# One decoder layer on one core: the last head pass and the way into cross-attention in a new order

**Profile.** How to read it: one execution, slowest core, us unless ns; L and a number is a source line. 1 busy time by engine, 2 the same in 40 slices (tenths; PEclk the granted TensorE clock), 3 DMA queues, 4 the chain that set the end, 5 groups by cost and what they waited for, 6 DMA issues and landing times.

```text
span 686.0 us, 10990 instructions
## 1 busy us (share of the span) xinstructions
PE 641.8 (94%) x3293; PEld 446.4 (65%) x3294; DVE 557.7 (81%) x880; ACT 465.9 (68%) x1271; POOL 420.7 (61%) x372
## 2 busy tenths in 40 slices
PE   8889989999999999999999999999768998978996
PEld 4566767877778778787787777855544544447552
DVE  5878989998999999999899999953652977998347
ACT  5597877979779798797987978866623555722100
POOL 1578799899999989989989998871221000012003
PEclk9999999999999999999999999999989999999998
DMA  6865812532351351253244224230010000020003
GB/s 212 259 164 153 242 36 50 154 91 62 108 138 45 88 162 36 66 152 88 47 117 131 46 77 139 47 109 0 1 61 1 1 0 1 1 97 2 0 1 122
DMA packets 29611, 56.72 MB, mean 83 GB/s; under 512 B 4720, under 2 KB 4976, under 8 KB 29040
## 3 DMA queue, kind: packets, MB, share of 16 engines
q1 hardware_dynamic: 29552, 56.02, 28.8%
HBM read 32.93 MB, written 2.10 MB: 51 GB/s over the span
## 4 chain that ended last, share of the span: by engine, by line
PE 71%; DVE 9%; ACT 3%; issue 2%; POOL 2%; POOLq 0%; DVEq 0%; ACTq 0%
PE ps L1471 21%; PE ps L1526 16%; PE ps L1534 8%; PE ps L1486 7%; PE ps L1514 7%; PE ps L1496 4%; PE ps L1775 3%; DVE arena L1330 2%; ACT arena L989 1%; PE ps L1657 1%; DVE arena L1303 1%; DVE w_area L1311 1%; DVE late L1297 1%; DVE y L1251 1%; PE ps L1766 1%
## 5 line engine op out<-in xcount | busy, mean ns | idle before, releaser
L1105 DVE SCALAR_TENSOR_TENSOR arena<-ps,arena 128x512 f32<-128x512 f32 x288 | 212.6, 745 | 15.9 <-PE ps L1471 4.1
L1471 PE MATMUL ps<-x_hi,w_sb 128*128 128x512 f32 x384 | 171.5, 447 | 5.2 <-ACT arena L784 2.2
L1471 PE MATMUL ps<-x_lo,w_sb 128*128 128x512 f32 x384 | 151.6, 395 | 0.0
L1133 DVE SCALAR_TENSOR_TENSOR y<-ps,arena,y 128x512 f32<-128x512 f32 x192 | 138.8, 744 | 15.4 <-PE ps L1526 11.2
L1526 PE MATMUL ps<-heads_hi,wo_sb 128*128 128x512 f32 x256 | 110.0, 430 | 7.4 <-DVE y L1133 5.8
L793 ACT ACTIVATE arena<-ps,small 128x128 f32<-128x128 f32 x256 | 90.9, 378 | 27.9 <-DVE small L1111 27.9
L618 POOL TENSOR_TENSOR arena<-arena,consts 128x512 f32<-128x512 f32 x75 | 96.8, 1290 | 20.9 <-DVE arena L1105 20.9
L642 POOL TENSOR_TENSOR y<-arena,y 128x512 f32<-128x512 f32 x64 | 82.4, 1287 | 41.3 <-ACT arena L834 39.2
L624 POOL TENSOR_TENSOR arena<-arena,consts 128x512 f32<-128x512 f32 x75 | 96.7, 1289 | 17.2 <-DMA arena<-arena 16.0
L1526 PE MATMUL ps<-heads_lo,wo_sb 128*128 128x512 f32 x256 | 101.6, 397 | 0.0
L634 POOL TENSOR_TENSOR arena<-arena 128x512 f32<-128x512 f32 x75 | 96.6, 1288 | 5.6
(11 more groups left out here) (139 smaller groups left out, 970.2 us busy)
## 6 DMA issues: line engine op xcount, KB each, us to landing
arena<-arena SPq DMA_DIRECT2D x160, 128.0 KB, 2.3
arena<-in_qkv SPq DMA_DIRECT2D x48, 256.0 KB, 4.0
arena<-in_o SPq DMA_DIRECT2D x32, 256.0 KB, 3.8
arena<-in_x_t SPq DMA_DIRECT2D x8, 256.0 KB, 4.1
y<-in_x SPq DMA_DIRECT2D x4, 512.0 KB, 4.6
arena<-in_ctx_t SPq DMA_DIRECT2D x4, 512.0 KB, 6.4
out<-y SPq DMA_DIRECT2D x8, 256.0 KB, 2.1
arena<-in_wk SPq DMA_DIRECT2D x1, 1024.0 KB, 5.1
```

Of the source, the lines that this page charges most:

```text
L1105: nc.vector.scalar_tensor_tensor(acc, group_bank(p, KC * c + g), scale_of(p // 2, c, g), acc, ALU.mult, ALU.add).then_inc(dve_scaled, 1)
L1133: nc.vector.scalar_tensor_tensor(dst, by_tile(out_bank(p, u)), out_scale_of(p // 2, u), dst, ALU.mult, ALU.add).then_inc(out_added, 1)
L1471: mm = nc.tensor.matmul(group_bank(p, u), w_sb[:, c, g, :], part[:, g, half * HALF:(half + 1) * HALF], start=(k == 0), stop=(k == 1))
```

**Timings so far.**

| | before |
|---|---|
| median of 3 runs | 686.75 us (685.23 to 690.6) |
| the profiled execution | 687.75 us, span 686.0 us |
| TensorE (PE) busy | 641.8 us, 94% |
| VectorE (DVE) busy | 557.7 us, 81% |
| ScalarE (ACT) busy | 465.9 us, 68% |
| GpSimd (POOL) busy | 420.7 us, 61% |

**Computes.**

```python
x = _layernorm(x + attn(x))        # 32 heads of 128, 8 groups of keys and values, weights of 4 bits with scales
x = _layernorm(x + xattn(x, ctx))  # 16 heads of 32
x = _layernorm(x + ffn(x))

def xattn(x, ctx):
    Q, K, V = x @ Wq.T + bq, ctx @ Wk.T + bk, ctx @ Wv.T + bv   # split into 16 heads
    scores = Q @ K.T / sqrt(32)
    attn = softmax(scores, axis=0)    # over the 8 sequences x 16 heads, per pair of tokens, not over the keys
    return attn @ V                   # transposed back, heads innermost
```

**Modification.** The last body of the loop is written out and reordered on TensorE, ScalarE and VectorE. The four units of keys of half 0 go through bank 7: unit 0 stands first, the others are cut into their four accumulating matmuls, which stand between the head products, the probabilities and the turns of `y`. The products of pass 14 get banks 0 to 2, those of pass 15 the four product banks in turn; `y` is turned through banks 0 to 2 (half 0) and 5 and 6 (half 1). Pass 15's products start after `turn_x` of two tiles. Between them and the scores of half 0 stand one unit of queries, the four turns of `y` of half 1, the other three units of queries, and the turns of half 1's normalised tiles, which stood between the units behind the scores. Keys, queries and `x2` have a buffer per half; the context comes in 8 pieces of 256 KB in the bodies of groups 1 and 2 instead of 4 of 512 KB in group 0.

```diff
+        assert at[0] <= HEADS_AT - KC * HALF, at[0]
+        k2_halves = [carve(KC, HALF, base=HEADS_AT - KC * HALF), late[:, 3072:3072 + KC * HALF].rearrange("p (a b) -> p a b", b=HALF)]
 
         def scale_of(j, c, g):
...
-
-
-        q2_t = carve(KC, T, base=16384)
+        x2_halves = [late[:, 5120:5120 + KC * HALF].rearrange("p (a b) -> p a b", b=HALF), carve(KC, HALF)]
+        q2_halves = [w_area[:, 0:KC * HALF].rearrange("p (a b) -> p a b", b=HALF), carve(KC, HALF, base=16384)]
         v2 = carve(NB, D, base=20480)
         wv2 = carve(KC, D, base=24576)
         ctx_t = carve(KC, T, base=28672)
         x_max = late[:, 0:XH * P]
-        x_sum = w_area[:, 0:XH * P]
-        k2_t = late[:, 3072:3072 + KC * T].rearrange("p (a b) -> p a b", b=T)
+        x_sum = late[:, 5120:5120 + XH * P]
         att_t = late[:, XH * P:XH * P + 2 * D].rearrange("p (s n) -> p s n", s=2)
         bias_v = late[:, 3072 + KC * T:3072 + KC * T + D]
...
@@ -409,6 +407,10 @@
 
         def out_bank(p, u):
 
+            if p == LAST - 1:
+                return banks[u % 3]
+            if p == LAST:
+                return product_ps[u % 4]
             return product_bank(f"O{u}")
 
...
@@ -463,19 +462,25 @@
 
         def turn_y_bank(b):
 
-            return banks[3 + b % 2] if b < BPH else banks[3]
+            return banks[b % 3] if b < BPH else banks[5 + b % 2]
 
         def turn2_bank(layer, b):
 
             if layer == 1:
                 return banks[5]
-            return banks[5 + b % 2] if b < BPH else banks[3]
+            return banks[3 + b % 2] if b < BPH else banks[5 + b % 2]
 
         def proj2_bank(i):
 
-            if i < BPH:
-                return product_bank(f"G{KC * K2_TILES[i]}")
+            if i < KC:
+                return banks[7]
+            if i < 2 * KC:
+                return banks[(3, 4, 0, 1)[i - KC]]
             return banks[i % 3]
+
+        def scores2_banks(b):
+
+            return ps[:, 4 * (b % 2):4 * (b % 2) + 4, :]
 
 
...
                     turn(2 * j + 1, c)
                     if j == 0 and k < BPH:
                         sp.dma_start(y[:, 2 * k:2 * k + 2, :], t["x"][:, 2 * k:2 * k + 2, :]).then_inc(y_in, 16)
+                    if j in (1, 2) and k < KC:
+                        half = slice((j - 1) * HALF, j * HALF)
+                        sp.dma_start(ctx_t[:, k, half], t["ctx_t"][:, k, half]).then_inc(ctx_in, 16)
 
...
@@ -726,8 +732,10 @@
             first_cos(4)
             phase(0)
             pool.wait_ge(y_in, 16 * BPH)
-            for f in range(1, 2 * NKV):
+            for f in range(1, LAST):
                 phase(f)
+            for u in (3, 7, 11, 15):
+                add_part(LAST - 1, u)
...
-            add_part(LAST, 11)
-            add_part(LAST, 15)
+            for u in (3, 7, 11, 15):
+                add_part(LAST, u)
             inverse_deviation(0, 4, 2)
             inverse_deviation(0, 6, 2)
...
@@ -1002,39 +1006,70 @@
             def copy_v2(b):
 
                 i = 4 * KC + b
-                act.wait_ge(proj2_done, i + 1)
+                act.wait_ge(proj2_done, UNIT_ORDER.index(i) + 1)
                 nc.scalar.activation(v2[:, b, :], proj2_bank(i), ACT.Copy).then_inc(proj2_copied, 1)
 
+            n = BPH * LAST
+            exps(n)
+            seed_mask(n + 2)
+            scale_out(LAST - 1, 3)
+            copy_k2(0)
+            exps(n + 1)
+            seed_mask(n + 3)
+            normalise(n)
+            scale_out(LAST - 1, 7)
+            normalise(n + 1)
+            exps(n + 2)
+            copy_probs(n)
+            scale_out(LAST - 1, 11)
+            copy_k2(1)
+            copy_heads(n)
+            copy_probs(n + 1)
+            exps(n + 3)
+            scale_out(LAST - 1, 15)
+            copy_heads(n + 1)
+            normalise(n + 2)
+            normalise(n + 3)
             copy_y(0)
             copy_y(1)
-            scale_out(LAST, 3)
+            copy_k2(2)
+            copy_probs(n + 2)
             copy_y(2)
             copy_y(3)
+            copy_heads(n + 2)
+            copy_probs(n + 3)
+            copy_heads(n + 3)
+            copy_k2(3)
+            copy_x_t(0, 0, x2_halves[0])
+            copy_x_t(0, 1, x2_halves[0])
+            scale_out(LAST, 3)
+            copy_x_t(0, 2, x2_halves[0])
+            copy_x_t(0, 3, x2_halves[0])
             scale_out(LAST, 7)
             scale_out(LAST, 11)
-            copy_x_t(0, 0, x2_t)
-            copy_x_t(0, 1, x2_t)
             scale_out(LAST, 15)
-            copy_x_t(0, 2, x2_t)
-            copy_x_t(0, 3, x2_t)
+            copy_q2(4)
             wait(act, part_added, QPK * 2 * NKV)
-            for n in range(KC):
-                copy_y(BPH + n)
-                copy_q2(KC + n)
+            for b in range(BPH):
+                copy_y(BPH + b)
+            for i in range(5, 8):
+                copy_q2(i)
+            for b in range(BPH):
+                copy_x_t(0, BPH + b, x2_halves[1])
             for b in range(BPH):
                 copy_scores2(b)
             act.wait_ge(params_in, 64)
-            for b in range(BPH):
-                copy_x_t(0, BPH + b, x2_t)
-                copy_k2(2 * KC + b)
-                if b > 1:
-                    exps2(b - 2)
+            copy_k2(8)
+            copy_k2(9)
+            exps2(0)
+            copy_k2(10)
+            exps2(1)
+            copy_k2(11)
+            exps2(2)
             copy_q2(12)
-            exps2(2)
-            copy_q2(13)
             exps2(3)
-            copy_q2(14)
-            copy_q2(15)
+            for i in range(13, 16):
+                copy_q2(i)
             for b in range(BPH):
                 copy_scores2(BPH + b)
...
-            add_out(LAST, 0)
-            add_out(LAST, 1)
+            def outs_before(*products):
+                for u in products:
+                    add_out(LAST - 1, u)
+
+            n = BPH * LAST
+            maxima(n)
+            maxima(n + 1)
+            outs_before(0, 1, 2)
+            inverse(n)
+            outs_before(4)
+            inverse(n + 1)
+            outs_before(5, 6, 8)
+            maxima(n + 2)
+            outs_before(9, 10)
+            cut_heads(n)
+            inverse(n + 2)
+            maxima(n + 3)
+            outs_before(12, 13, 14)
+            inverse(n + 3)
+            cut_heads(n + 1)
             layernorm_stats(0, 0, 2, y_ready)
-            add_out(LAST, 2)
-            add_out(LAST, 4)
+            cut_heads(n + 2)
             layernorm_apply(0, 0, 2)
             layernorm_stats(0, 2, 2, y_ready)
-            add_out(LAST, 5)
-            add_out(LAST, 6)
+            cut_heads(n + 3)
             layernorm_apply(0, 2, 2)
-            for u in (8, 9, 10, 12, 13, 14):
-                add_out(LAST, u)
+            for u in range(OUTS):
+                if not out_by_act(u):
+                    add_out(LAST, u)
             for first, count in LN_GROUPS[0][2:]:
                 layernorm_stats(0, first, count, y_ready)
                 layernorm_apply(0, first, count)
...
@@ -1521,7 +1577,14 @@
                     wait(pe, heads_ready, BPH * (p + 1))
                 if nt == 0:
                     wait(pe, wo_ready, QPK * (p // 2) + h + 1)
-                wait_product_bank(p + 1, f"O{u}")
+                if p < LAST - 1:
+                    wait_product_bank(p + 1, f"O{u}")
+                elif p == LAST - 1 and u >= 3:
+                    wait_out_read(pe, p, u - 3)
+                elif p == LAST:
+                    wait(pe, proj2_copied, KC)
+                    if u >= 4:
+                        wait_out_read(pe, p, u - 4)
                 for k, part in enumerate((heads_hi, heads_lo)):
                     mm = nc.tensor.matmul(out_bank(p, u), wo_sb[:, h, nt * P:(nt + 1) * P], part[:, half, h, :],
...
+                        project(f + 1, c, g)
 
                 def outs(*products):
                     if f > 0:
@@ -1640,9 +1699,6 @@
             pe.wait_ge(mask_ready, 3)
             for f in range(LAST):
                 phase(f)
-            pe.wait_ge(k2_in, 16)
-            pe.wait_ge(ctx_in, 16 * KC)
-            phase(LAST)
 
 
             def turn_x(layer, b):
...
@@ -1650,8 +1706,8 @@
                 pe.wait_ge(normed, layer * NB + b + 1)
                 if layer == 1:
                     wait(pe, x_t_ready, NB + b)
-                else:
-                    wait(pe, x_t_ready, b - 1 if b < BPH else b)
+                elif b % BPH > 1:
+                    wait(pe, x_t_ready, b - 1)
                 bank = turn2_bank(layer, b)
                 for g in range(KC):
                     mm = nc.tensor.transpose(bank[:, g * P:(g + 1) * P], y[:, b, g * P:(g + 1) * P], ident)
@@ -1662,7 +1718,8 @@
                 last = LAST + b // BPH
                 pe.wait_ge(out_added, DVE_TILES * QPK * last)
                 pe.wait_ge(part_added, QPK * last)
-                wait(pe, y_ready, b - 1 if b < BPH else b)
+                if b == 3 or b > BPH + 1:
```

(127 more changed lines are left out.)

**Forecast.** TensorE, with holes, was taken to bound the last head pass up to the cross-attention scores. Gains of 6.5 + 1.5 - 1 = 7 us, plus about 1 us from turns no longer alternating, gave 678.7 us, range 673.5 to 684.5.

**After the run.** Change in run time: -1.6%.

| | before | after |
|---|---|---|
| median | 687.19 us (4 runs, 685.23 to 690.6) | 677.44 us (4 runs, 676.55 to 678.25) |
| ratio | 1 | 0.9835, 95% interval 0.9804 to 0.9866 |
| span of the profiled execution | 686.0 us | 674.8 us |

What follows compares the result with a forecast made beforehand.

Steps and rivals of the forecast that it cites:

- the loads of the context: Loading the context in small pieces instead of large ones: counted as nothing.
- Waits of TensorE, 6.5 of 10.3 us to go: 451 to 528 us: waits for VectorE's adds 5.8, GpSimd's parts 2.9, pass start 1.6 us; about 6.5 us go.
- The clock, 1.5 us: Over the last products TensorE, kept busy, holds its clock: some 1.5 us gained of an estimated 2.6 us loss.
- The turns ahead of the scores, no net cost: Half 1's turns move before the scores: copies exposed about 1 us, about 1 us gained as turns stop alternating with units.
- The way to the other side, 692 us: Keys hold up head products, 10.3 us stay, half 1's layernorm adds some 5 us: 692 us; chance 0.05 (slower over 1%).

Runs made afterwards that it cites:

- the new order of the tail alone: Kernel before with only the new order behind the last pass (y of half 0 turned whole, normalised, two x tiles turned, then pass 15's output products): 690.20 us, ratio 1.0033.
- the old tail: Changed kernel with the old order behind the last pass (y turns, half 0's layernorm and x turns between pass 15's output products): 685.72 us, ratio 0.9960.

**Why the prediction was right, and which terms were wrong.**

The forecast was 678.7 us, a gain of 8 us on the 686.75 us measured by then, within 673.5 to 684.5. Measured were 677.44 us against 687.19 us, a gain of 9.75 us. The direction and the place of most of the gain were right: where the forecast looked for 8 us, between the start of the last pass and the second scores, the traces show 7.6 us. The other 2.4 us came from the loads of the context, which the forecast had set at nothing.

**Main cause.** TensorE works through a fixed list, and in the kernel before, the layernorm of half 0 lay between the output products of the last pass: VectorE took its steps between the adds that free the product banks, and TensorE waited for those adds, 3.10 us at the longest, with 2.3 us of layernorm steps in front of the add. The change takes the layernorm's latency out of there and puts it under the end of the pass, where pieces of keys and the weighings of values keep TensorE busy (22.02 of 22.90 us from there through these products). From the first to the last output product of pass 15 it took 18.4 us before (490.77 to 509.13 us) and 8.8 us after (490.33 to 499.14 us); two more turns of 0.44 us each lie between them before. With the turns and layernorm put back between the products, and everything else as changed, 5.09 of the 5.85 us gained between the pass before and the scores were lost (685.72 us in all). It takes the parts together: with the three later units of keys whole again, 5.42 of them were lost (684.88 us); the new order of the tail alone, on the kernel before, made it slower (690.20 us against 688.22), and with the products' own banks besides it gained 1.7 us of that stretch (686.21 us against 688.04). The gains of the parts don't add up: with the tail alone the waits for the adds fell from 5.8 to 3.0 us, but those for GpSimd's parts grew from 2.9 to 3.7 us and one of 2.1 us for the layernorm came in, and the changed kernel has none of these. Two parts were not tested by themselves, the first unit of keys at the start of the pass and the unit of queries in front of the turns of `y` of half 1; the traces show that the waits there, 1.6 and 1.5 us, are gone.

**Waits of TensorE, 6.5 of 10.3 us to go: right in sum.** All three waits named (for VectorE's adds, for GpSimd's parts, at the start of the pass) are gone, 10.3 us. The others up to the scores grew from 2.0 to 5.4 us, above all the 2.2 us for one copy of turned probabilities. Net 6.9 us, and that is all of TensorE's idle time in this stretch: 12.24 us before, 5.35 after.

**The clock, 1.5 us: the size came out, the reason only in part.** The argument was that TensorE, kept busy, holds its clock over the last products. Over those it does: 1.00 (2.4 GHz), against 0.51 from 501.6 to 508.0 us before, nearly all of it at 1.2 GHz. But the clock fell at another place, to a mean of 0.78 over the 7.6 us behind the 2.2 us wait, where the products take 0.63 us each instead of 0.39. By the busy time in these windows the loss went from 3.1 us (0.49 x 6.34) to 1.6 us (0.22 x 7.40), so an estimated 1.5 us came back (the forecast had put the whole loss at 2.6 us). The stretch is 5.85 us shorter, the 6.9 us of idle time less 1.04 us by which TensorE's busy time rose. Four turns of 0.44 us that moved into the stretch, less the 1.5 us of clock, make 0.3 us of that; where the other 0.8 us of busy time come from stays open.

The Trainium skill, page "TensorE: Matmul & The Clock Gate", section "What's actually happening", says that a hardware monitor sets the engine's clock, 1.2 or 2.4 GHz, by how busy it has been recently. The traces agree in that the low stretch follows idle time in both kernels (waits of 3.10 and 1.43 us before, of 2.15 us after); but with the old tail put back a wait of 2.59 us was followed by a clock of 1.00.

**The turns ahead of the scores, no net cost: nearly right.** The forecast set 1 us of exposed copies against 1 us gained between the units. The stretch from the first to the second scores became 1.71 us shorter, and the first scores came 2.30 us later than with the turns put back between the units: by the traces a net loss of 0.58 us, which the whole times (677.44 and 676.49 us) can't tell from nothing. So the gain ahead of the first scores, forecast as 7 us (6.5 + 1.5 - 1), was 5.85 us, and the one behind them 1.7 us instead of 1.

**The loads of the context, counted as nothing: wrong.** This is the step that failed. They bring 2.4 us in a part of the kernel 350 us ahead of the rest of the change. Without them the traces' gain is 5.85 + 1.71 = 7.6 us, so the range held without this step too. The mechanism was in the trace of the kernel before: GpSimd idle 2.39 us for a half-turn (a copy within SBUF for the rotary embedding) that was issued behind a piece of context, and TensorE 2.1 us for GpSimd's sum, in just the body where the 512 KB pieces were issued. With the new loads alone that body took 28.11 instead of 30.49 us; the time, 686.14 us against 688.22 us, agrees but is no proof by itself (ratio 0.9954 to 1.0002).

**The way to the other side, 692 us: it exists, but not here.** It was that the keys hold up the products and the softmax chain while the 10.3 us of waits stay, and that half 1's layernorm adds some 5 us. With whole units of keys at the same places the first part happened: the last weighing of values came 5.4 us later, and the kernel took 684.88 us. It is the cutting into pieces that avoids it. Of the second part, the turns of half 1 ahead of the scores cost 2.30 us, not 5.

**What to carry to other kernels.**

When a latency chain (turn, statistics, normalise, turn) stands between products whose banks the same engine must free, move the chain under work that TensorE has anyway, and cut that work into pieces as long as the waits; here whole units in front of steps that became ready while they ran cost nearly all that the reorder brought (5.42 of 5.85 us). Test such a change as a whole as well as by parts, since one part alone can be slower, as the new tail was here. Look, for every load that a change moves, at what else the DMA engines carry in the body it leaves, even when it is far from the end of the kernel.

**What was not expected of the hardware.**

Two copies of 128 KB within SBUF, issued 1.8 us after a 512 KB load, were used 5.3 us after their issue instead of 2.9, at a mean DMA share of 0.65 in that body (0.51 with the loads elsewhere): free bandwidth on average did not keep a short copy from being late.

After the second scores all these kernels run nearly the same list, and seven of the eight profiled executions took 120.79 to 120.89 us from there to the end (one 122.28 us). The stretches between common points of two traces were steadier than the whole times, which spread over 685.12 to 691.34 us for the kernel before. Not all are as steady: the stretch in the middle, from the turn of pass 3's values to the last weighing of pass 14, in which the kernels differ by pieces of context only, took 358.32 to 359.31 us in seven of them and 360.29 us in the one that was also long at the end.
